# GpSimd's affine rows tile by tile in a four-layer graph-attention kernel

## Chip, core and metric

The kernel runs on one core of a Trainium2 chip. The metric is the device time of one execution in microseconds. Engines are named as in the profile: PE (TensorE, the matrix engine), DVE (VectorE), ACT (ScalarE), POOL (GpSimd), SP (SyncE).

## What is computed

For 16 graphs of 512 nodes with 256 features each, four layers follow one another, each with a residual and a layer norm around it: L0 (graph attention with ELU), L1 (three attention blocks with a feed-forward network each), L2 (graph attention that keeps the 16 largest weights of a row) and L3 (attention with eight heads). The part that the change touches is the gain and shift of the layer norms inside L1:

```python
def layernorm(x, gamma, beta):
    mu = jnp.mean(x, axis=-1, keepdims=True)
    var = jnp.var(x, axis=-1, keepdims=True)
    return (x - mu) * jax.lax.rsqrt(var + EPS) * gamma + beta
...
        h = layernorm(x + agg, g1[l], beta1[l])
        ff = jax.nn.gelu(h @ W1[l] + b1[l], approximate=False) @ W2[l] + b2[l]
        x = layernorm(h + ff, g2[l], beta2[l])
```

## The kernel before

**Tiles and slots.** A graph's 512 nodes are four tiles of 128 rows (NT = 4), and two tiles make a half (HT = 2). Two graphs are in work at a time, in two slots (s = 0, 1), each with its own buffers: T (scores and weights, 128 x 4 x 512), HX, X, X1 and R (128 x 4 x 256), pos0 and pos1 (the mask), XT (features transposed).

**The order.** All engines walk one list, HALF (lines 84 to 140), in which each entry is a stage of one of the slots: "middle" is the slot that is at L0 to L1.1, "ending" the one that is at L1.2 to L3 and "starting" the next graph of the same slot. A list of this kind, a half-batch, is gone through once for each graph, with the two slots taking turns; every engine does its own part of each stage in the order of the list, in a stream written out at build time, and waits on semaphores for the others.

**A norm of L1.** VectorE makes the sum in R, the statistics (L718, L723) and var_eps (L727). GpSimd raises it to the power -0.5 (`rsqrt`, L503). VectorE writes (x - mean) * rstd into HX (`normalize`, L732, one instruction for each tile). Then TensorE transposes HX, and the gain and shift of the transposed features are applied by ScalarE and VectorE as they evacuate them (L972, L775). Apart from that, GpSimd makes the rows with gain and shift for later residuals: `affine` (L506 to L514) multiplies HX of a half by the gain into R (after the attention, stages ha0 and ha1) or X (after the feed-forward, xa0 and xa1), waits for that to land, and adds the shift. After xa1 of L1.0 it also adds a shift to all four tiles of X1 (L547) and then issues the load of the next graph's adjacency (L474). Rows of R are read by L784 (after the feed-forward), rows of X by L745 and L1152, X1 by L803.

**Beside it.** On VectorE the mask goes onto the scores with a row maximum (L648 in L2, L651 in the layers before, both read T and pos), then leaky ReLU (L658, T with T) and the row's bound neg_max (L663). ScalarE takes the exponential (L942) once neg_max is there. TensorE transposes rows of X1 or HX (L1067), and makes the first feed-forward product (L1174) from XT that L972 and L775 have written. L630 evacuates other transposes, L1203 projects queries and keys.

**The stages around the three places that the prediction speaks of.** Place (a): in the list `norm0` of L1.0 is followed by "zs0 mx0" of L2 in the other slot, and a little later by "zs1 exp0" of L2 and "hT0 ha0 sum1" of L1.0. GpSimd has nothing to do for the stages between, so it runs ha0 as soon as norm0 has written HX. Place (b): "f113 xsum0" of L1.0, "sum0" of L2, "xnorm0 xa0" of L1.0, then "norm0 agg1" of L2 (which writes X1; the profile leaves the buffers' numbers out, and X1 stands as X). Place (c): mx0 of L0 beside an ha of L1.2 in the other slot.

Of the kernel before, what the change touches and what calls it, by code (L numbers as in the profile page):

```python
# [9 lines left out]
ALU = mybir.AluOpType  # L10
ACT = mybir.ActivationFunctionType

P = 128
# [44 lines left out]
def build(nc, x, adj, w0, a01, a02, attn_w, attn_b, w1, b1, w2, b2, g1, beta1, g2, beta2,  # L58
          w2g, a2g, wq, wk, wv, wo, out):
    B, N, D = x.shape  # L60
    L, _, F = w1.shape
    NT = N // P
# [4 lines left out]
    HT = NT // 2  # L67
# [89 lines left out]
    with ExitStack() as ctx:  # L157
        def sb(name, shape, dt=F32):
            return ctx.enter_context(nc.sbuf_tensor(name, shape, dt))

        def pair(name, shape, dt=F32):
            return [sb(f"{name}_{s}", shape, dt) for s in range(SLOTS)]
# [4 lines left out]
        def signal(name, events, first=0):  # L167
            return Events([sem(f"{name}_{s}") for s in range(SLOTS)], events, first)
# [18 lines left out]
        beta2_sb = sb("beta2_sb", [P, L, D])  # L187
# [11 lines left out]
        HX = pair("HX", [P, NT, D])  # L199
        X = pair("X", [P, NT, D])  # L200
        X1 = pair("X1", [P, NT, D])
# [125 lines left out]
        affine_half = signal("affine_half", affines)  # L327
        affine_done = signal("affine_done", affines)
        x1_shifted = signal("x1_shifted", [("L1", 1)])

        def hold(eng, name="vector"):
            eng.sem_inc(held[name], 1)
# [27 lines left out]
        def tiles(half):  # L360
            return range(half * HT, (half + 1) * HT)

        def half_rows(half):
            return slice(half * HT, (half + 1) * HT)
# [6 lines left out]
        def walk(it, order, stages):  # L371
            for s, ahead, stage, key in order:
                if stage in stages:
                    stages[stage](s, Batch(it, ahead), key)

        def walk_opening(order, stages, wait_weights):

            left = list(WEIGHTS)
            for s, ahead, stage, key in order:
                if stage in stages:  # L380
                    while key in left:
                        wait_weights(left.pop(0))
                    stages[stage](s, Batch(0, ahead), key)
            for key in left:
                wait_weights(key)
# [85 lines left out]
        @block.gpsimd  # L471
        def _(pool):
            def load_adj(s, it):
                pool.dma_start(pos1[s][:], adj[it.times(SLOTS, s)].rearrange("(t p) j -> p t j", p=P))\  # L474
                    .then_inc(adj_in.sems[s], 16)

            for s in range(SLOTS):
                load_adj(s, Batch(0, 0))
            pool.memset(ident[:], 0.0).then_inc(consts, 1)
            pool.memset(no_diag[:], 1.0).then_inc(consts, 1)  # L480
            pool.memset(minus_half[:], -0.5).then_inc(consts, 1)
            pool.memset(head_rows[:], 1.0).then_inc(consts, 1)
            pool.wait_ge(consts, 4)
            for m, fill_with in ((ident, 1.0), (no_diag, 0.0)):
                pool.affine_select(out=m[:], in_=m[:], compare_op=ALU.not_equal, fill=fill_with, base=0,
                                   pattern=[[-1, P]], channel_multiplier=1).then_inc(consts, 1)

            pool.affine_select(out=head_rows[:], in_=head_rows[:], compare_op=ALU.is_ge, fill=0.0, base=0,
                               pattern=[[1, P]], channel_multiplier=-DK).then_inc(consts, 1)
            pool.wait_ge(consts, N_CONSTS - 1)  # L490
            pool.affine_select(out=head_rows[:], in_=head_rows[:], compare_op=ALU.is_ge, fill=0.0, base=DK - 1,
                               pattern=[[-1, P]], channel_multiplier=DK).then_inc(consts, 1)
            pool.wait_ge(consts, N_CONSTS)

            def wait_weights(key):
                pool.wait_ge(loaded[key], 16 * N_LOADS[key])
                hold(pool, "gpsimd")
                pool.wait_ge(folded[key], N_FOLDED[key])
                hold(pool, "gpsimd")

            def rsqrt(s, it, key, half):
                pool.wait_ge(var_ready.sems[s], var_ready.value(it, key, half))
                pool.tensor_tensor(rstd[s][:, half_rows(half)], var_eps[s][:, half_rows(half)], minus_half[:], ALU.pow)\  # L503
                    .then_inc(rstd_ready.sems[s], 1)

            def affine(s, it, key, half, dst, gain, shift):  # L506
                l = L1K.index(key[:4])
                at = half_rows(half)
                pool.wait_ge(normed.sems[s], normed.value(it, key, half))
                pool.tensor_tensor(dst[:, at, :], HX[s][:, at, :], gain[:, l:l + 1, :].broadcast_to([P, HT, D]), ALU.mult)\  # L510
                    .then_inc(affine_half.sems[s], 1)
                pool.wait_ge(affine_half.sems[s], affine_half.value(it, key, half))
                pool.tensor_tensor(dst[:, at, :], dst[:, at, :], shift[:, l:l + 1, :].broadcast_to([P, HT, D]), ALU.add)\
                    .then_inc(affine_done.sems[s], 1)  # L514

            def after_sum(half):
                def stage(s, it, key):
                    rsqrt(s, it, key + " h" if key in L1K else key, half)
                return stage

            def h_affine(half):
                def stage(s, it, key):
                    if key in L1K:
                        affine(s, it, key + " h", half, R[s], g1_sb, c1_sb)
                return stage

            def after_xsum(half):
                def stage(s, it, key):
                    rsqrt(s, it, key + " x", half)
                return stage  # L530

            def after_x(half):
                def stage(s, it, key):
                    if key == L1K[-1]:
                        rsqrt(s, it, "L1", half)
                return stage

            def x_affine(half):
                def stage(s, it, key):
                    if key == L1K[-1]:  # L540
                        return
                    if key == L1K[0] and half == 0:
                        pool.wait_ge(sent.sems[s], it.times(32, 32))
                        hold(pool, "gpsimd")
                    affine(s, it, key + " x", half, X[s], g2_sb, beta2_sb)
                    if key == L1K[0] and half == 1:
                        pool.tensor_tensor(X1[s][:], X1[s][:], beta2_sb[:, L - 1:L, :].broadcast_to([P, NT, D]), ALU.add)\  # L547
                            .then_inc(x1_shifted.sems[s], 1)
                return stage

            def load_next(s, it, key):
                if it.is_number(PAIRS - 1):
                    return

                pool.wait_ge(max_done.sems[s], max_done.value(it, L1K[-1], NT - 1))
                hold(pool, "gpsimd")
                load_adj(s, it.next())

            stages = {"load": load_next, "sum0": after_sum(0), "sum1": after_sum(1), "ha0": h_affine(0), "ha1": h_affine(1),
                      "xsum0": after_xsum(0), "xsum1": after_xsum(1), "xnorm0": after_x(0), "xnorm1": after_x(1), "xa0": x_affine(0), "xa1": x_affine(1),  # L560
                      "ysum0": after_sum(0), "ysum1": after_sum(1)}
            walk_opening(opening, stages, wait_weights)
            with pool.Fori(0, PAIRS - 1) as it:
                walk(it, to_a, stages)
                walk(it + 1, to_b, stages)
            walk(PAIRS - 1, closing, stages)
# [760 lines left out]
```

## Time and profile before

| what | us |
|---|---|
| runs of the kernel | 3896.2, 3891.89, 3895.77 |
| median | 3895.77 |
| profiled execution | 3898.82 |
| its span, first to last instruction | 3896.9 |

The profile is one execution. Its span lies 1.9 us under that execution's time. A line of a group gives the line of the kernel, engine, operation, written and read buffers with their shapes, how many; behind the bar the busy time in us and the mean in ns of one, and behind the second bar the idle time of the engine before them with what ended it. A line of the timeline gives start and duration in us; where instructions of one kind stand together they are merged, with their count behind an x; in square brackets stands the idle time of the engine before it, and what ended it. PEld is TensorE's loading of weights. GpSimd's durations are rough.

### The profile page before, as it was taken

What the parts mean: (1) busy time and instruction counts of PE and PEld (TensorE: products, weight loads), DVE (VectorE), ACT (ScalarE), POOL (GpSimd) and SP (SyncE); (2) the same over time, 40 slices, a digit from 0 to 9 for tenths busy, and PEclk for the clock granted to TensorE, in tenths of its full rate; (3) what the DMA queues carried; (4) which work ended last, traced back from release to release, by engine and by line L of the source; (5) the groups of instructions that cost most, each with busy time, mean ns of one, the idle gap of its engine ahead of it and who ended that gap; (6) DMA issues with size and microseconds to landing.
All of it is one profiled execution on the core that took longest, in us unless ns stands there. A gap on an engine that the chain in (4) does not pass through costs nothing.

```text
span 3896.9 us, 60670 instructions
## 1 busy us (share of the span) xinstructions
PE 3453.9 (89%) x18816; PEld 2690.3 (69%) x18816; DVE 2408.7 (62%) x6661; ACT 2204.8 (57%) x4383; POOL 695.6 (18%) x684
## 2 busy tenths in 40 slices
PE   6789989898998989989898898989989899898976
PEld 5667767767777677777777677677767777677653
DVE  3366676666657566676666756566666666766554
ACT  2256556565564746556575564746646565565633
POOL 1211121121212111121121211112121121211110
PEclk8799999999999999999999999999999999999988
DMA  5000000000000000000000000000000000000000
GB/s 129 0 1 12 7 12 7 6 6 6 12 7 6 6 6 12 7 12 6 1 12 7 12 7 6 7 7 12 6 12 7 1 12 6 12 7 1 1 6 6
DMA packets 42354, 39.73 MB, mean 10 GB/s; under 512 B 10017, under 2 KB 40993, under 8 KB 42017
## 3 DMA queue, kind: packets, MB, share of 16 engines
q1 hardware_dynamic: 33568, 27.17, 2.4%
q0 software_dynamic: 8448, 8.39, 1.5%
q8 instruction: 172, 2.82, 0.3%
q14 instruction: 166, 1.35, 0.1%
HBM read 35.55 MB, written 8.39 MB: 11 GB/s over the span
## 4 chain that ended last, share of the span: by engine, by line
PE 48%; issue 33%; DVE 8%; ACT 5%; POOL 5%; DVEq 0%; DMA 0%; POOLq 0%; ACTq 0%; SPq 0%
PE acc L1188 7%; PE work L1174 7%; PE acc L1152 6%; PE work L1097 4%; PE acc L1223 4%; PE acc L1254 3%; POOL rstd L503 3%; PE acc L1235 3%; PE work L1203 2%; PE acc L1283 2%; PE work L1067 2%; PE work L1110 2%; ACT PT L1000 2%; PE work L1235 2%; PE work L1138 1%
## 5 line engine op out<-in xcount | busy, mean ns | idle before, releaser
L1174 PE MATMUL work<-XT,w_sb 128*128 128x256 f32 x3072 | 740.6, 389 | 79.6 <-ACT XT L972 60.9
L503 POOL TENSOR_TENSOR rstd<-var_eps,minus_half 128x2 f32<-128x2 f32 x320 | 233.5, 730 | 3027.9 <-DVE var_eps L727 3027.9
L1188 PE MATMUL acc<-w_sb,gT 128*128 128x256 f32 x3072 | 741.3, 389 | 0.0
L1174 PEld LDWEIGHTS work<-XT,w_sb 128*128 128x128 f32 x3072 | 565.6, 192 | 215.5 <-issue 60.1
L1188 PEld LDWEIGHTS acc<-w_sb,gT 128*128 128x128 f32 x3072 | 588.4, 196 | 101.2 <-issue 22.8
L982 ACT ACTIVATE gT<-work,b_sb 128x256 f32<-128x256 f32 x768 | 346.4, 473 | 227.0 <-PE work L1174 222.5
L1152 PE MATMUL acc<-X,PT 128*128 128x256 f32 x1536 | 359.8, 388 | 32.0 <-ACT PT L950 31.3
L1152 PEld LDWEIGHTS acc<-X,PT 128*128 128x128 f32 x1536 | 292.1, 194 | 86.9 <-issue 48.5
L711 DVE COPY PT<-work 128x512 f32<-128x512 f32 x160 | 110.2, 688 | 237.4 <-PE work L1138 234.7
L718 DVE BATCH_NORM_STATS2 stats<-R 128x6 f32<-128x256 f32 x640 | 240.9, 418 | 11.0
L1152 PE MATMUL acc<-V,PT 128*128 128x256 f32 x1024 | 234.7, 382 | 4.0 <-ACT PT L950 3.8
L982 ACT ACT_TABLE_LOAD x183 | 234.8, 1283 | 3.2
L920 ACT ACTIVATE V<-work 128x258 f32<-128x258 f32 (+1 forms) x192 | 74.1, 386 | 282.5 <-PE work L1097 282.5
L651 DVE CUSTOM_DVE_ANT_0 T<-T,pos 128x512 f32<-128x512 f32 x256 | 178.8, 735 | 63.1 <-ACT T L928 63.1
L658 DVE SCALAR_TENSOR_TENSOR T<-T 128x512 f32<-128x512 f32 x320 | 217.2, 684 | 0.0
L1152 PEld LDWEIGHTS acc<-V,PT 128*128 128x128 f32 x1024 | 192.8, 191 | 31.6 <-issue 4.6
L942 ACT ACTIVATE T<-T,neg_max 128x512 f32<-128x512 f32 x256 | 182.2, 713 | 55.2 <-DVE neg_max L663 51.4
L950 ACT ACTIVATE PT<-work 128x512 f32<-128x512 f32 x160 | 94.7, 592 | 207.7 <-PE work L1138 207.7
L1138 PE MATMUL work<-ident,T 128*128 128x128 f32 x1280 | 176.8, 278 | 31.2 <-ACT T L942 18.4
L928 ACT ACTIVATE T<-work,s 128x512 f32<-128x512 f32 x192 | 117.9, 688 | 144.5 <-PE work L1126 144.5
L1138 PEld LDWEIGHTS work<-ident,T 128*128 128x128 f32 x1280 | 152.7, 143 | 62.5 <-ACT T L942 25.0
L1000 ACT ACTIVATE PT<-PT,head_min 128x512 f32<-128x512 f32 x256 | 182.7, 715 | 0.5
(146 smaller groups left out, 6015.0 us busy)
## 6 DMA issues: line engine op xcount, KB each, us to landing
HX<-in_x SPq DMA_DIRECT2D x16, 512.0 KB, 3.9
pos<-in_adj POOLq DMA_DIRECT2D x16, 512.0 KB, 5.5
out<-X SPq DMA_DIRECT2D x32, 256.0 KB, 2.1
w_sb<-in_L_gnn_W SPq DMA_DIRECT2D x6, 1024.0 KB, 7.9
g_sb<-in_L_gnn_g SPq DMA_DIRECT2D x6, 128.0 KB, 4.7
c_sb<-in_L_gnn_beta SPq DMA_DIRECT2D x3, 128.0 KB, 4.3
PT<-in_L_gnn_b SPq DMA_DIRECT2D x3, 128.0 KB, 5.5
beta_sb<-in_L_gnn_beta SPq DMA_DIRECT2D x1, 384.0 KB, 7.7
```

Source lines behind the costliest of these rows:

```text
L503: pool.tensor_tensor(rstd[s][:, half_rows(half)], var_eps[s][:, half_rows(half)], minus_half[:], ALU.pow)\
L651: dve.tensor_tensor_reduce(T[s][:, t, :], T[s][:, t, :], pos[s][:, t, :], 1.0, HIGHEST, ALU.add, ALU.min, neg_row[s][:, t:t + 1]).then_inc ...
L658: dve.scalar_tensor_tensor(T[s][:, t, :], T[s][:, t, :], ALPHA[key], T[s][:, t, :], ALU.mult, ALU.max if key == "L2" else ALU.min).then_in ...
L718: last = dve.bn_stats(stats[s][:, t, :], R[s][:, t, :])
L942: act.activation(to, T[s][:, t, :], ACT.Exp, bias=neg_max[s][:, t:t + 1], scale=1.0 if key == "L2" else -1.0, accum_out=den[s][:, t:t + 1] ...
L982: act.activation(gT[s][:, f, :], u.bank[:, 0:HN], ACT.Gelu, bias=b1_sb[:, l, f:f + 1]).then_inc(u.evacuated, 1)
L1000: act.activation(z, z, ACT.Exp, bias=head_min[s][:, n:n + 1], scale=-1.0, accum_out=den3[s][:, m, half * HT + i, r:r + 1]).then_inc(exp_do ...
L1138: last = pe.transpose(u.bank[:, j * P:(j + 1) * P], T[s][:, t, j * P:(j + 1) * P], ident[:])
L1152: last = pe.matmul(acc[s][half][:, t % HT, :], PT[s][:, j, t * P:(t + 1) * P], src[s][:, j, 0:D], start=(j == 0 and t % HT == 0), stop=(j ...
L1174: last = pe.matmul(u.bank[:, 0:HN], w1_sb[:, l, c, f * P:(f + 1) * P], XT[s][:, c, half * HN:(half + 1) * HN], start=(c == 0), stop=(c == ...
L1188: last = pe.matmul(acc[s][half][:, i, :], gT[s][:, f, i * P:(i + 1) * P], w2_sb[:, l, f, :], start=(f == 0 and i == 0), stop=(f == FC - 1) ...
L1235: last = pe.transpose(use.bank[:, j * P:(j + 1) * P], score_tile(s, n)[:, j * P:(j + 1) * P], ident[:])
```

## The change

In `affine` each of the two instructions over a half (a 128 x 2 x 256 operand, the gain or shift row repeated over the two tiles) becomes one instruction for each of the two tiles, 128 x 256, and the shift of X1 becomes four instructions in place of one. The semaphores are raised by the last instruction of each group; waits and order stay.

```diff
             def affine(s, it, key, half, dst, gain, shift):
                 l = L1K.index(key[:4])
-                at = half_rows(half)
                 pool.wait_ge(normed.sems[s], normed.value(it, key, half))
-                pool.tensor_tensor(dst[:, at, :], HX[s][:, at, :], gain[:, l:l + 1, :].broadcast_to([P, HT, D]), ALU.mult)\
-                    .then_inc(affine_half.sems[s], 1)
+
+                for t in tiles(half):
+                    last = pool.tensor_tensor(dst[:, t, :], HX[s][:, t, :], gain[:, l, :], ALU.mult)
+                last.then_inc(affine_half.sems[s], 1)
                 pool.wait_ge(affine_half.sems[s], affine_half.value(it, key, half))
-                pool.tensor_tensor(dst[:, at, :], dst[:, at, :], shift[:, l:l + 1, :].broadcast_to([P, HT, D]), ALU.add)\
-                    .then_inc(affine_done.sems[s], 1)
+                for t in tiles(half):
+                    last = pool.tensor_tensor(dst[:, t, :], dst[:, t, :], shift[:, l, :], ALU.add)
+                last.then_inc(affine_done.sems[s], 1)
...
                     if key == L1K[0] and half == 1:
-                        pool.tensor_tensor(X1[s][:], X1[s][:], beta2_sb[:, L - 1:L, :].broadcast_to([P, NT, D]), ALU.add)\
-                            .then_inc(x1_shifted.sems[s], 1)
+                        for t in range(NT):
+                            last = pool.tensor_tensor(X1[s][:, t, :], X1[s][:, t, :], beta2_sb[:, L - 1, :], ALU.add)
+                        last.then_inc(x1_shifted.sems[s], 1)
```

## Rows read from the trace of the kernel before

**Rows 1.** The page: busy time, share of the span and instructions of each engine.

```profile
PE 3453.9 (89%) x18816; PEld 2690.3 (69%) x18816; DVE 2408.7 (62%) x6661; ACT 2204.8 (57%) x4383; POOL 695.6 (18%) x684
```

**Rows 2.** Groups of GpSimd by form: busy us, mean ns | idle before, releaser.

```profile
L510 POOL TENSOR_TENSOR R<-HX,g_sb 128x512 f32<-128x512 f32 x96 | 121.9, 1270 | 91.8 <-DVE HX L732 89.3 <-DVE wg_sb L575 2.5
L510 POOL TENSOR_TENSOR X<-HX,g_sb 128x512 f32<-128x512 f32 x64 | 81.4, 1272 | 64.0 <-DVE HX L732 64.0
...
L547 POOL TENSOR_TENSOR X<-X,beta_sb 128x1024 f32<-128x1024 f32 x16 | 37.6, 2349 | 0.0
```

**Rows 3.** Line L513 by source: who waited for it (nothing stands between these two).

```profile
who waited for it (us, times):
busy tenths in 40 slices 0000000000000000000000000000000000000000
```

**Rows 4.** Groups of VectorE by form, in the columns of rows 2.

```profile
L658 DVE SCALAR_TENSOR_TENSOR T<-T 128x512 f32<-128x512 f32 x320 | 217.2, 684 | 0.0
...
L732 DVE TENSOR_SCALAR X<-R,mean_var,rstd 128x256 f32<-128x256 f32 x256 | 123.3, 524 | 38.7 <-POOL rstd L503 37.9
L732 DVE TENSOR_SCALAR HX<-R,mean_var,rstd 128x256 f32<-128x256 f32 x320 | 117.4, 409 | 81.8 <-POOL rstd L503 81.1
...
L648 DVE CUSTOM_DVE_ANT_0 T<-T,pos 128x512 f32<-128x512 f32 x64 | 69.8, 1126 | 11.8 <-ACT T L928 11.8
```

**Rows 5.** Timeline at place (a): start us, us, engine line op, [idle before <-releaser].

```profile
1680.78 1.27 POOL L510 TENSOR_TENSOR R<-HX,g_sb 128x512 f32<-128x512 f32 x1 [0.85 <-DVE HX L732]
1681.09 1.51 DVE L648 CUSTOM_DVE_ANT_0 T<-T,pos 128x512 f32<-128x512 f32 x1 [0.39 <-ACT T L928]
1682.13 1.59 POOL L513 TENSOR_TENSOR R<-R,c_sb 128x512 f32<-128x512 f32 x1
...
1682.53 1.74 DVE L648 CUSTOM_DVE_ANT_0 T<-T,pos 128x512 f32<-128x512 f32 x1
...
1684.27 0.68 DVE L658 SCALAR_TENSOR_TENSOR T<-T 128x512 f32<-128x512 f32 x1
...
1685.01 0.67 DVE L658 SCALAR_TENSOR_TENSOR T<-T 128x512 f32<-128x512 f32 x1
...
1686.57 0.55 ACT L972 ACTIVATE XT<-work,beta1t_sb,g1t_sb 128x256 f32<-128x256 f32 x1
...
1687.35 1.19 PE L1174 MATMUL work<-XT,w_sb 128*128 128x256 f32 x2 [3.27 <-ACT XT L972]
```

**Rows 6.** Timeline at place (b), all engines.

```profile
1720.37 0.73 DVE L732 TENSOR_SCALAR HX<-R,mean_var,rstd 128x256 f32<-128x256 f32 x2
...
1721.29 1.27 POOL L510 TENSOR_TENSOR X<-HX,g_sb 128x512 f32<-128x512 f32 x1
1721.36 2.69 DVE L732 TENSOR_SCALAR X<-R,mean_var,rstd 128x256 f32<-128x256 f32 x2 [0.26 <-POOL rstd L503]
...
1722.63 1.27 POOL L513 TENSOR_TENSOR X<-X,beta_sb 128x512 f32<-128x512 f32 x1
...
1724.11 0.66 PE L1067 MATMUL work<-ident,X 128*128 128x128 f32 x4 [0.56 <-DVE X L732]
...
1731.38 1.10 PE L1203 MATMUL work<-XT,wq_sb 128*128 128x512 f32 x2 [0.56 <-DVE XT L630]
```

**Rows 7.** Timeline at place (c), VectorE and ScalarE.

```profile
1622.67 1.52 DVE L651 CUSTOM_DVE_ANT_0 T<-T,pos 128x512 f32<-128x512 f32 x1
...
1626.01 0.15 DVE L663 SCALAR_TENSOR_TENSOR neg_max<-neg_row 128x1 f32<-128x1 f32 x1
...
1628.15 0.72 ACT L942 ACTIVATE T<-T,neg_max 128x512 f32<-128x512 f32 x1
```

**Rows 8.** Timeline of GpSimd: two instructions that follow without a wait.

```profile
1500.51 1.26 POOL L513 TENSOR_TENSOR X<-X,beta_sb 128x512 f32<-128x512 f32 x1
1501.73 2.35 POOL L547 TENSOR_TENSOR X<-X,beta_sb 128x1024 f32<-128x1024 f32 x1
```

**Rows 9.** Timeline of GpSimd: the reciprocal root that follows an affine soonest.

```profile
1850.77 0.70 POOL L503 TENSOR_TENSOR rstd<-var_eps,minus_half 128x2 f32<-128x2 f32 x1 [0.92 <-DVE var_eps L727]
```

## The prediction

> **What bounds the kernel now.** I read the page first: TensorE is busy for 3453.9 us of the span and GpSimd for 695.6 [rows 1]. GpSimd has room, so what the split costs or brings must come through the engines that stand beside it. Next the groups by line with shapes apart: an affine pass over half a batch (512 columns) takes 1.27 us and the shift of X1 (1024 columns) 2.35 [rows 2]. Two sizes give a line: (2.35 - 1.27) us over 512 columns is 2.11 ns a column, and what is left of 1.27 is 0.19 us for the instruction.
>
> The view by source line says who waits for the affines: nobody [rows 3]. Where an affine waits for somebody, or holds somebody up, is seen in the DVE groups by form [rows 4]. L732 writing X has a mean of 524 ns, but the same operation writing HX takes 409. L648 has a mean of 1126 ns, though a 128x512 pass with nothing beside it takes about 684 (L658 in the same rows). The excess is (1126 - 684) ns x 64 = 28.3 us at L648 and (524 - 409) x 256 = 29.4 us at L732. Some 58 us of VectorE time are thus spent blocked, and the timeline shows by what.
>
> *Place (a)* [rows 5]: L648 starts 0.31 us into GpSimd's first affine pass and takes 1.51 us. It ends at 1682.60, 0.55 us after that pass ended (1682.05). The second L648 starts at 1682.53, behind a GpSimd pass that has waited since 1682.13, and ends at 1684.27, 0.55 us after that one ended (1683.72). GpSimd's second pass is itself stretched to 1.59 us. So whichever engine asked first has the port to the end of its instruction, and then the other that has been waiting gets it, even ahead of an instruction of VectorE that follows without a wait. *Place (b)* [rows 6]: two L732 tiles of X together take 2.69 us, where the two of HX just before took 0.73; they start 0.07 us into one GpSimd pass and end 0.15 us after the next. *Place (c)* [rows 7]: one L651 takes 1.52 us, for a shape that L658 does in 0.68 [rows 4].
>
> How often: the two L648 of (a) lose 0.83 + 1.06 us, and 28.3/1.89 is 15; the pair of (b) loses 1.96 us, and 29.4/1.96 is 15. With 16 batches in the kernel, each place comes once for every batch but one.
>
> TensorE pays at two of them. In (a) the chain is L648, L648, L658, L663, then the two exponentials on ScalarE (L942), then L972, then the first feed-forward matmuls: TensorE idles 3.27 us until L972 [rows 5]. In (b) TensorE idles 0.56 us for X [rows 6]. In (c) nobody does: L663 has the second tile's neg_max at 1626.16, and ScalarE's first exponential there starts at 1628.15 without a wait, so VectorE has 2 us to spare [rows 7].
>
> **The change, part by part.**
>
> *Price of a tile.* No row has 256 columns. By the line it is 0.19 + 256 x 2.11 ns = 0.73 us. Bounds: 0.54 (no cost of the instruction at all) and 0.83 (half of 1.27 plus 0.19 again). I take 0.73, from the two rows that lie nearest. That the gain row is now read plainly and not as a repeated operand isn't shown by any row; these bounds hold it too. Back to back without a wait, an instruction starts 0.04 us before the one ahead has ended [rows 8], so a half needs 0.73 + 0.69 + 0.07 + 0.73 + 0.69 = 2.91 us in place of 2.61 (0.07 is the step from L510 to L513 over the semaphore, rows 5). The shift of X1 needs 2.80 in place of 2.35.
>
> *GpSimd itself.* 160 halves x 2 x 0.19 + 16 x 3 x 0.19 us = 70 us more work. It costs nothing: nobody waits for it [rows 3]; the tightest successor, a reciprocal square root, comes after 0.92 us of idle time behind an affine [rows 9], and 0.30 us of that goes. After the last x affine stands the issue of the next adjacency load; it slips by 0.30 + 0.45 us or so, and its reader is the mask stage, which in the written order comes only after the whole multi-head stage (L3). No wait is added and nothing is moved on any queue; SP's queue is untouched.
>
> *Place (b).* First tile of the gain pass: 1721.29 to 1722.02. L732 has waited since 1721.36, so it goes next and ends 0.15 us later, at 1722.17. GpSimd's second tile runs to about 1722.72, the second L732 ends at 1722.87, in place of 1724.05. TensorE has the rows it needs before its own queue is free at 1723.55 (1724.11 - 0.56). Its idle 0.56 us goes whole: 15 x 0.56 = 8.4 us. What is late next is TensorE's own work.
>
> *Place (a).* First tile 1680.78 to 1681.51; L648 ends 1682.06; second tile to 1682.62; the second L648 ends 1683.17 (1684.27 before). Then the first shift tile (started 1682.69) goes to 1683.72, and L658 comes up against it. No row shows L658 beside an affine. If it is blocked as L648 is, it ends at 1684.27, the last shift tile at 1684.82 and the second L658 at 1685.37; before, that was 1685.68. The second exponential and L972 come 0.3 us earlier, and so does TensorE. If L658 is free, all of it moves with L648: 1.1 us. I take 0.3, since L648 is the nearest row: like L658 it reads its whole tile from SBUF twice over (T and pos there, T and T here). The Trainium skill (SBUF — State Buffer, Who interferes with whom) has it that a VectorE instruction with two SBUF inputs contends with a GpSimd instruction that reads SBUF; by that L658 is blocked and 0.3 stands, by the other reading (a) gives 1.1. Sum here: 15 x 0.3 = 4.5 us. At 0.54 or 0.83 us a tile, four tiles in a row move (a) by some 0.4 us either way, 15 x 0.4 = 6 us; (b) has 0.68 us of slack and doesn't feel it.
>
> *Place (c).* Nothing: at worst L651's partner ends 0.1 us later, under ScalarE's cover; if that cover were gone it would cost 15 x 0.1 us.
>
> *New collisions.* An affine that ends 0.3 us later can catch a VectorE pass that just missed it. That costs at most 0.3 us of VectorE, and only where VectorE is late for TensorE.
>
> Sum: -8.4 - 4.5 = -12.9 us. The profiled execution took 3898.82 us (span 3896.9 plus 1.9), 3 us above the median of the runs, 3895.77; the difference is taken over to the median: 3883.
>
> **The rivals.**
>
> *More (about -25 us, 3871).* L658 isn't blocked: 15 x (1.1 + 0.56) = 24.9 us. For it: L658 names one tile only, and no row has it beside an affine. Against it: L648 and L651, the same size with two operands in SBUF, are both blocked [rows 5, 7].
>
> *Given back (-8 to 0 us, 3888 to 3896).* TensorE arrives earlier and waits at the next place: 7 us after (b) it idles 0.56 us for L630 [rows 6]. If what stands behind that wait doesn't move along, the 8.4 us are lost, and 4.5 are left; if (a) is taken back, 8.4 are left. Against it: L630's chain starts from TensorE's own transposes, so it moves too.
>
> *Slower (about +9 us, 3905).* GpSimd keeps the port over two instructions that follow without a wait: the second tile is already under way when the first ends [rows 8], so VectorE gets no turn between them. Then a pass holds it for 0.73 + 0.69 = 1.42 us and not 1.27. In (a) the chain is 2 x 0.15 later, in (b) too: 15 x 0.6 = 9 us. The place that decides is 1722.02 in (b): who comes next, L732 or the second tile. The Trainium skill (GPSIMD Engine Reference, Instruction dispatch) says that each of GpSimd's cores starts the next instruction as soon as its own share is done, and nothing holds it back; the overlap of 0.04 us agrees, and by that rule the hold may not break and the sum would be +9. Against it: VectorE's two L648 follow each other in the same way, the second started before the first ended, and GpSimd got its turn between them [rows 5].
>
> That the split isn't made in the program is no case: every tile is an instruction of its own.
>
> **How the numbers follow.** A measurement of this kernel tells some 0.2% (8 us) from no change. Forecast 0.47, its own range 3877 to 3889 by the bounds of a tile's price; more 0.11; given back 0.25; slower 0.14; 0.03 for what I have not seen, mostly slower. Faster by over 0.2%: 0.47 + 0.11 less 0.02 for the forecast's edge, 0.56; within: 0.25 and that edge and the low edge of the slower case, 0.29; slower: 0.15. Range: 3869 to 3903 takes in the first three cases and a part of the fourth.
>
> **What would show it.** Right: L732 writing X falls to a pair of about 1.5 us in (b), TensorE's 0.56 us there is gone; L648's pair ends near 1.1 us sooner; L658 grows to over 1 us in (a); TensorE's 3.27 us in (a) shrink to about 3.0; affine tiles at 0.73 with some stretched by VectorE. Wrong: L732's pair in (b) at 2.9 us or more (GpSimd keeps the port), L658 unchanged beside an affine tile (more), or both idle times shrunk with an equal time new elsewhere on TensorE (given back).

## The result, and the profile after

| | us |
|---|---|
| the changed kernel, median of 20 runs (lowest to highest) | 3885.86 (3876.29 to 3908.05) |
| the kernel before, median of 20 runs | 3895.57 (3890.6 to 3902.31) |
| ratio, 95% interval | 0.9979 (0.997 to 0.9989) |
| forecast | 3883.0 (3869 to 3903) |

By the medians the changed kernel is 9.7 us faster, by the ratio 8.2, and its interval goes from 4.3 to 11.7 us; 12.9 were forecast. The profiled execution of the changed kernel is the slowest of its 20 runs, 3908.05 us, so its span says nothing of the gain. It has to be read together with the granted clock. The view of the cores, the changed kernel first and the kernel before second:

```profile
core 0: 3906.1 us, clock 0.941
```

```profile
core 0: 3896.9 us, clock 0.946
```

Span times clock is 3676 us after (3906.1 x 0.941) and 3686 before (3896.9 x 0.946). Over the 20 runs of the changed kernel this product stays between 3672 and 3680, while the spans go from 3874.3 (clock 0.949) to 3906.1 (0.941). The two kernels thus differ by some 10 us of work and waits, and what one run has more than another is almost all clock. The pages agree: TensorE's idle time (span less busy time) fell by 11.4 us, from 443.0 (3896.9 - 3453.9) to 431.6 (3906.1 - 3474.5), while its busy time for the same 18816 records rose by 20.6.

GpSimd's groups by form after the change, in the columns of [rows 2] (`affine` now has its gain pass on L511, its shift pass on L515 and the shift of X1 on L550):

```profile
L511 POOL TENSOR_TENSOR R<-HX,g_sb 128x256 f32<-128x256 f32 x192 | 141.7, 758 | 91.8 <-DVE HX L735 89.3 <-DVE wg_sb L578 2.5
L511 POOL TENSOR_TENSOR X<-HX,g_sb 128x256 f32<-128x256 f32 x128 | 91.2, 733 | 64.0 <-DVE HX L735 64.0
...
L550 POOL TENSOR_TENSOR X<-X,beta_sb 128x256 f32<-128x256 f32 x64 | 44.3, 724 | 0.0
```

A tile that meets nobody takes 0.72 to 0.73 us. Those that write R have a higher mean since some of them are now stretched by VectorE. Who waited for the shift passes, from the view by source line of L515; as in [rows 3], nobody:

```profile
who waited for it (us, times):
busy tenths in 40 slices 0000000000000000000000000000000000000000
```

VectorE's groups by form, against [rows 4] (L735 was L732, L651 was L648):

```profile
L735 DVE TENSOR_SCALAR HX<-R,mean_var,rstd 128x256 f32<-128x256 f32 x320 | 117.4, 409 | 81.8 <-POOL rstd L503 81.1
...
L735 DVE TENSOR_SCALAR X<-R,mean_var,rstd 128x256 f32<-128x256 f32 x256 | 106.0, 456 | 38.7 <-POOL rstd L503 37.9
...
L651 DVE CUSTOM_DVE_ANT_0 T<-T,pos 128x512 f32<-128x512 f32 x64 | 54.1, 881 | 13.1 <-ACT T L931 13.1
```

The mean of L735 writing X fell from 524 to 456 ns, that of the mask pass L651 from 1126 to 881. Place (a), against [rows 5]; merged rows hold both tiles of a pass:

```profile
1685.16 1.86 POOL L511 TENSOR_TENSOR R<-HX,g_sb 128x256 f32<-128x256 f32 x2 [0.85 <-DVE HX L735]
1685.47 0.97 DVE L651 CUSTOM_DVE_ANT_0 T<-T,pos 128x512 f32<-128x512 f32 x1 [0.39 <-ACT T L931]
...
1686.37 1.20 DVE L651 CUSTOM_DVE_ANT_0 T<-T,pos 128x512 f32<-128x512 f32 x1
1687.10 2.19 POOL L515 TENSOR_TENSOR R<-R,c_sb 128x256 f32<-128x256 f32 x2
...
1687.57 1.14 DVE L661 SCALAR_TENSOR_TENSOR T<-T 128x512 f32<-128x512 f32 x1
...
1688.63 0.67 DVE L666 SCALAR_TENSOR_TENSOR neg_max<-neg_row 128x1 f32<-128x1 f32 x1
...
1689.29 0.68 DVE L661 SCALAR_TENSOR_TENSOR T<-T 128x512 f32<-128x512 f32 x1
...
1689.89 0.15 DVE L666 SCALAR_TENSOR_TENSOR neg_max<-neg_row 128x1 f32<-128x1 f32 x1
...
1690.85 0.55 ACT L975 ACTIVATE XT<-work,beta1t_sb,g1t_sb 128x256 f32<-128x256 f32 x1
...
1691.63 0.67 PE L1177 MATMUL work<-XT,w_sb 128*128 128x256 f32 x2 [3.18 <-ACT XT L975]
```

The two mask passes end 2.41 us after the affine began (1687.57 - 1685.16); before it was 3.49 (1684.27 - 1680.78). But the leaky ReLU L661 now takes 1.14 us, and behind it neg_max (L666), a 128x1 pass that takes 0.15 when free, takes 0.67. The second leaky ReLU starts only 4.13 us after the affine began, before 4.23. TensorE starts the feed-forward at 6.47 us, before at 6.57, and its idle time went from 3.27 to 3.18 us. Place (b), against [rows 6]:

```profile
1724.34 3.61 PE L1191 MATMUL acc<-w_sb,gT 128*128 128x256 f32 x16
...
1725.69 1.46 POOL L511 TENSOR_TENSOR X<-HX,g_sb 128x256 f32<-128x256 f32 x2
1725.76 1.54 DVE L735 TENSOR_SCALAR X<-R,mean_var,rstd 128x256 f32<-128x256 f32 x2 [0.26 <-POOL rstd L503]
...
1727.23 1.41 POOL L515 TENSOR_TENSOR X<-X,beta_sb 128x256 f32<-128x256 f32 x2
...
1727.79 0.60 PE L1070 MATMUL work<-ident,X 128*128 128x128 f32 x4
```

The pair of X normalizations takes 1.54 us in place of 2.69. TensorE goes from L1191 straight on to the transposes of X: no idle time stands at that row, where 0.56 us stood. The first instruction of each pair, in a window that ends before the second begins:

```profile
1725.69 0.72 POOL L511 TENSOR_TENSOR X<-HX,g_sb 128x256 f32<-128x256 f32 x1
1725.76 0.81 DVE L735 TENSOR_SCALAR X<-R,mean_var,rstd 128x256 f32<-128x256 f32 x1 [0.26 <-POOL rstd L503]
```

The first L735 ends at 1726.57, 0.16 us behind the first tile, while the pair of tiles goes on to 1727.15.

### The profile page after: what moved, and what is told of

It reads as the page before. It is cut to its first block, busy times and chain, and to the rows that moved or that the text cites. A ratio compares the mean times of both kernels' runs of the same rounds, so it can differ in the third digit from the quotient of the medians.

```text
span 3906.1 us, 61038 instructions
## 1 busy us (share of the span) xinstructions
PE 3474.5 (89%) x18816; PEld 2712.9 (69%) x18816; DVE 2389.8 (61%) x6661; ACT 2203.6 (56%) x4383; POOL 767.7 (20%) x1052
## 4 chain that ended last, share of the span: by engine, by line
PE 62%; issue 22%; ACT 7%; DVE 6%; POOL 3%; DVEq 0%; DMA 0%; POOLq 0%; ACTq 0%; SPq 0%
PE work L1177 14%; PE acc L1191 11%; PE acc L1155 9%; PE work L1100 5%; PE acc L1226 4%; PE acc L1257 3%; PE acc L1238 3%; PE acc L1286 2%; PE work L1070 2%; PE work L1206 2%; POOL rstd L503 2%; PE work L1113 2%; ACT PT L1003 2%; PE work L1141 2%; PE work L1238 2%
## 5 line engine op out<-in xcount | busy, mean ns | idle before, releaser
L1177 PE MATMUL work<-XT,w_sb 128*128 128x256 f32 x3072 | 755.6, 395 | 77.7 <-ACT XT L975 58.7
L1191 PE MATMUL acc<-w_sb,gT 128*128 128x256 f32 x3072 | 737.7, 388 | 0.0
L1177 PEld LDWEIGHTS work<-XT,w_sb 128*128 128x128 f32 x3072 | 578.0, 196 | 216.2 <-issue 58.0
L1191 PEld LDWEIGHTS acc<-w_sb,gT 128*128 128x128 f32 x3072 | 587.3, 195 | 98.8 <-issue 22.7
L661 DVE SCALAR_TENSOR_TENSOR T<-T 128x512 f32<-128x512 f32 x320 | 223.5, 703 | 0.0
L654 DVE CUSTOM_DVE_ANT_0 T<-T,pos 128x512 f32<-128x512 f32 x256 | 180.6, 742 | 68.3 <-ACT T L931 68.2
```

The lines of the kernel that those rows point to most:

```text
L661: dve.scalar_tensor_tensor(T[s][:, t, :], T[s][:, t, :], ALPHA[key], T[s][:, t, :], ALU.mult, ALU.max if key == "L2" else ALU.min).then_in ...
L1177: last = pe.matmul(u.bank[:, 0:HN], w1_sb[:, l, c, f * P:(f + 1) * P], XT[s][:, c, half * HN:(half + 1) * HN], start=(c == 0), stop=(c == ...
L1191: last = pe.matmul(acc[s][half][:, i, :], gT[s][:, f, i * P:(i + 1) * P], w2_sb[:, l, f, :], start=(f == 0 and i == 0), stop=(f == FC - 1) ...
```

## The experiments

Twelve kernels ran, each timed against the kernel before on the same chip. First, parts of the change and other ways to the same end.

**Only X by tiles.**

```diff
-                    affine(s, it, key + " x", half, X[s], g2_sb, beta2_sb)
+                    affine_tiles(s, it, key + " x", half, X[s], g2_sb, beta2_sb)
```

(`affine_tiles` is the changed `affine`, `affine` the old one; the shift of X1 is the old one too.)

> Only the affines that write X go tile by tile (place b); those that write R and the shift of X1 stay whole. Port theory (VectorE's blocked instructions at places a and b carry the whole change): TensorE's 0.56 us ahead of the X transposes is gone, the 3.27 us at (a) stay; 15 x 0.56 = 8.4 us, ratio to the kernel before 0.998. Rival, that (a) carries the change: ratio 1.000. Rival, that only the granted clock moved by chance: ratio anywhere within 0.003 of 1 and span times granted clock as before (about 3686 us).

Measured: 0.9979 (0.9963 to 0.9994), as much as the whole change. TensorE's waits in the kernel before, and then here (waited for: us in total, times, longest):

```profile
PE work L1174 <- ACT XT L972: 60.9, 45, 3.3
...
PE work L1067 <- DVE X L732: 48.5, 34, 7.9
```

```profile
PE work L1186 <- ACT XT L984: 60.9, 45, 3.3
...
PE work L1079 <- DVE X L744: 38.7, 18, 7.9
```

The waits for X lose 9.8 us: the 0.55 us of (b) are gone in all 15 half-batches (8.2 us), and a wait of 1.5 us at another place, some 47 us ahead of (b), comes in 13 half-batches in place of 14. Those of the feed-forward for ScalarE lose nothing. As far as the time can tell, place (b) carries the change; that (a) carries it falls. That only the clock moved falls too: span times clock has a median of 3677 us over these 12 runs and 3685 over the 29 of the kernel before that were timed with them.

**Only R by tiles.** The same edit at `affine(s, it, key + " h", half, R[s], g1_sb, c1_sb)` alone.

> Only the affines that write R go tile by tile (places a and c). By the prediction's sizing (a) gives 0.3 us, 15 x 0.3 = 4.5 us, ratio 0.9988; by the trace of the changed kernel (TensorE's idle time there 3.18 in place of 3.27 us, because the small neg_max pass is blocked as well) 15 x 0.1 = 1.5 us, ratio 0.9996. The 0.56 us at (b) stay. Rival, that (a) carries the change: 0.9975.

Measured: 0.9993 (0.9982 to 1.0004). The time alone does not tell the two sizes apart; the waits do:

```profile
PE work L1186 <- ACT XT L984: 58.6, 45, 3.2
...
PE work L1079 <- DVE X L744: 44.1, 31, 7.9
```

The feed-forward's wait lost 2.3 us, not 4.5: in 14 of the 15 half-batches it is 3.05 to 3.18 us and was 3.15 to 3.28, so 0.1 us each, and in one it is 2.32. The waits for X lost 4.4 us as well, but not at (b), where 0.5 to 0.56 us stand in all 15 half-batches as before: the wait of 1.5 us some 47 us ahead of (b) came in 11 half-batches in place of 14. Its number differs in other runs too; why is not shown.

**GpSimd waits at place (a).** Whole affines as before, and a stage for GpSimd that precedes ha0 in the list:

```diff
+            def after_mx0(s, it, key):
+                if key == "L2":
+                    pool.wait_ge(neg_max_ready.sems[s], neg_max_ready.value(it, key, HT - 1))
+                    hold(pool, "gpsimd")
...
-                      "ysum0": after_sum(0), "ysum1": after_sum(1)}
+                      "ysum0": after_sum(0), "ysum1": after_sum(1),
+                      "mx0": after_mx0}
```

> Affines whole as before; GpSimd waits ahead of the R affine of place (a) until L2's first-half neg_max is there, so nothing of VectorE's mask and leaky-ReLU passes meets it. Port theory: both mask passes fall to 0.69 us, VectorE is 1.9 us earlier, TensorE's 3.27 us shrink to about 1.4: 15 x 1.9 = 28 us, ratio 0.993. Rival, that the gain is given back at the next wait (statistics of the second half, whose reciprocal root may stand 0.3 us behind the later affine): under 10 us, ratio 0.998 or more.

Measured: 0.988 (0.9863 to 0.9897), 46 us. The timeline at (a):

```profile
1662.94 0.69 DVE L654 CUSTOM_DVE_ANT_0 T<-T,pos 128x512 f32<-128x512 f32 x1 [0.39 <-ACT T L934]
...
1663.56 0.69 DVE L654 CUSTOM_DVE_ANT_0 T<-T,pos 128x512 f32<-128x512 f32 x1
...
1664.23 0.68 DVE L664 SCALAR_TENSOR_TENSOR T<-T 128x512 f32<-128x512 f32 x1
...
1665.90 1.27 POOL L510 TENSOR_TENSOR R<-HX,g_sb 128x512 f32<-128x512 f32 x1 [4.12 <-DVE neg_max L669]
...
1667.32 3.04 PE L1180 MATMUL work<-XT,w_sb 128*128 128x256 f32 x13 [1.40 <-ACT XT L978]
```

Both mask passes and the leaky ReLU now take 0.68 to 0.69 us, the affine starts at 1665.90 when they are done, and TensorE idles 1.40 us, as expected by the theory that the two engines take turns at a port. But 15 x 1.87 us is 28, and 46 were gained. The other 18 us were not in the theory. In the two pages they stand as TensorE's busy time: for the same 18816 records it fell from 3453.9 to 3438.2 us, while the idle time fell by 27.8 (443.0 to 415.2). The part on the clock, below, is about them.

**X's affine behind norm0 at place (b).** Whole affines, in another order:

```diff
-        ("ending", "L2", "sum0"), ("middle", "L1.0", "xnorm0 xa0"), ("ending", "L2", "norm0 agg1"),
-        ("middle", "L1.0", "f210 f211"), ("ending", "L3", "xT0"), ("ending", "L2", "sum1"),
+        ("ending", "L2", "sum0"), ("middle", "L1.0", "xnorm0"), ("ending", "L2", "norm0 agg1"),
+        ("middle", "L1.0", "xa0 f210 f211"), ("ending", "L3", "xT0"), ("ending", "L2", "sum1"),
...
+            def after_norm0(s, it, key):
+                if key == "L2":
+                    pool.wait_ge(normed.sems[s], normed.value(it, key, 0))
+                    hold(pool, "gpsimd")
```

> Affines whole as before; the X affine of place (b) stands behind L2's norm0 in GpSimd's order and waits for it. Port theory: the pair of X normalizations falls from 2.69 to 0.73 us, TensorE's 0.56 us there is gone: 15 x 0.56 = 8.4 us, ratio 0.998, the same as with tiles in e1. Rival, that smaller instructions as such help (not the port): no gain, ratio 1.000.

Measured: 0.9972 (0.9953 to 0.9992). At (b):

```profile
1709.25 0.74 DVE L738 TENSOR_SCALAR X<-R,mean_var,rstd 128x256 f32<-128x256 f32 x2 [0.26 <-POOL rstd L503]
...
1710.33 1.27 POOL L510 TENSOR_TENSOR X<-HX,g_sb 128x512 f32<-128x512 f32 x1 [1.12 <-DVE X L738]
...
1711.28 0.60 PE L1073 MATMUL work<-ident,X 128*128 128x128 f32 x4
```

The pair takes 0.74 us, whole affines and all, and TensorE does not wait. It is the meeting with GpSimd's passes that cost time, not the size of the instructions. TensorE is only free at its own time: the ratio is the changed kernel's within the interval, so that 0.74 us bought more than 1.54 isn't shown.

**Both orders.** The last two edits together.

> Affines whole; the wait of place (a) and the new order of place (b) together. Port theory: both idle times of TensorE shrink as in the two single runs, (a) to 1.40 us and (b) to none; the gains add: 0.988 x 0.9978, ratio 0.986 (some 55 us). Clock theory beside it: the clock is no longer granted at its lower level behind (a) and the runs lie close together, within 10 us. Rival, that the two gains share a cover: ratio 0.988 as with the wait alone.

Measured: 0.9871 (0.9853 to 0.989), 3844.18 us (3838.53 to 3850.91), the fastest of all and clear of both kernels. Its interval holds the sum of the two gains as well as the wait alone, so the time does not settle whether they add fully. TensorE's idle time does: it fell by 27.8 us with the wait, by 9.2 with the order (443.0 to 433.8) and by 37.2 with both (to 405.8).

**Pieces of 128 columns.** Whole X1 shift; each half in eight instructions:

```diff
+                pieces = [(t, slice(c * P, (c + 1) * P)) for t in tiles(half) for c in range(DC)]
+                for t, at in pieces:
+                    last = pool.tensor_tensor(dst[:, t, at], HX[s][:, t, at], gain[:, l, at], ALU.mult)
+                last.then_inc(affine_half.sems[s], 1)
...
+                for t, at in pieces:
+                    last = pool.tensor_tensor(dst[:, t, at], dst[:, t, at], shift[:, l, at], ALU.add)
+                last.then_inc(affine_done.sems[s], 1)
```

> Affines in pieces of 128 columns (eight instructions for a half), shift of X1 whole. Port theory: a blocked pass of VectorE waits for one piece of about 0.46 us, of which 0.19 is hidden behind VectorE's own turn; at (a) VectorE ends 0.7 to 0.9 us earlier than before, TensorE's idle time there is 2.4 to 2.6 us, at (b) none; ratio 0.995 or a little less. Rival, that 0.19 us for each further instruction and the more frequent turns eat it up: idle time at (a) 3.2 us or more, ratio 0.998 as with two tiles.

Measured: 0.9919 (0.9901 to 0.9936), clear of the 0.995 that was expected; at (a) TensorE idles 2.36 us, as expected. TensorE's idle time fell by 25.5 us (443.0 to 417.5) and its busy time by 12.3 (3453.9 to 3441.6), so here too a part of the gain is not waits. The four gain pieces and VectorE there:

```profile
1661.04 3.04 POOL L511 TENSOR_TENSOR R<-HX,g_sb 128x128 f32<-128x128 f32 x4 [0.85 <-DVE HX L734]
1661.34 0.69 DVE L650 CUSTOM_DVE_ANT_0 T<-T,pos 128x512 f32<-128x512 f32 x1 [0.39 <-ACT T L930]
...
1661.97 0.93 DVE L650 CUSTOM_DVE_ANT_0 T<-T,pos 128x512 f32<-128x512 f32 x1
...
1662.90 0.86 DVE L660 SCALAR_TENSOR_TENSOR T<-T 128x512 f32<-128x512 f32 x1
...
1663.69 0.41 DVE L665 SCALAR_TENSOR_TENSOR neg_max<-neg_row 128x1 f32<-128x1 f32 x1
```

VectorE's passes take 0.69, 0.93 and 0.86 us where the changed kernel has 0.97, 1.20 and 1.14, and neg_max 0.41 for 0.67: the shorter the piece, the shorter the block. GpSimd pays with 3.04 us for a gain pass of 1.27, and nobody waits for it.

**Tiles and the wait at (a).** The changed kernel with `after_mx0`.

> The changed kernel (tile by tile) with the wait of place (a) added. Port theory: (a) is free by the wait, (b) by the tiles: ratio to the kernel before 0.986, the same as with whole instructions in a new order. Rival, that the affine, which now starts later and takes 0.3 us longer, holds up the reciprocal root of the second half (0.24 us of idle time ahead of it with whole instructions): up to 0.1 us a half-batch on VectorE, ratio 0.987.

Measured: 0.9877 (0.9859 to 0.9896), like whole affines in both orders, and by the time alone like the wait without tiles (0.988). TensorE's idle time is 405.8 us, as in both orders, and 415.2 with the wait alone: by that the tiles still give what they gave at (b).

**Only the shift of X1.** The last part of the diff alone.

> Only the shift of X1 goes tile by tile. Both theories: nothing waits for it and no VectorE pass meets it, ratio 1.000 within 0.002; GpSimd's busy time grows by 16 x 0.55 us (four tiles of 0.73 in place of 2.35).

Measured: 1.0001 (0.9988 to 1.0014), as expected; GpSimd's busy time went from 695.6 to 702.2 us.

**The clock behind place (a).** The kernel before, by windows: us, then busy us and count for PE, PEld, DVE, ACT and POOL, then the granted clock. First one half-batch, its idle stretch and what follows; then another:

```profile
1449.90:1453.20 3.30, 0.03 (x2) 0.04 (x1) 3.27 (x12) 2.22 (x6) 0.00 (x0) 1.00 0.00 0
1453.20:1456.60 3.40, 3.40 (x16) 2.82 (x16) 1.57 (x7) 2.48 (x4) 1.44 (x2) 1.00 0.03 5
1684.10:1687.10 3.00, 0.00 (x0) 0.00 (x0) 2.97 (x12) 1.99 (x5) 0.00 (x0) 1.00 0.00 0
1687.30:1690.50 3.20, 3.15 (x8) 2.55 (x9) 1.63 (x7) 1.59 (x2) 1.19 (x2) 0.50 0.00 0
```

TensorE idles alike in both. (The trace has two records for each of these matmuls, as the 12 matmuls put in below stand there as 24; the counts are of records.) In the first case the clock stays at its upper level (2.4 GHz) and 16 matmuls fit into the next 3.4 us; in the second it falls to half (1.2 GHz) and 8 matmuls take 3.2. All 15 idle stretches at (a) are 3.15 to 3.28 us long here; in the 3.3 us behind them the clock was below its upper level in 5 of the 15. In the profiled run of the changed kernel, its slowest, it was so in 13 of 15 (idle for 3.06 to 3.19 us, one 2.32); with the wait at (a), idle for 1.3 to 1.4 us, in none; the same holds where the new order or the tiles come on top of the wait. To see what this costs, TensorE was given matmuls that nobody reads, ahead of its wait at (a):

```diff
+                    if key == L1K[0] and half == 0 and quarter == 0:
+                        pe.wait_ge(acc_evacuated[0].sems[s], acc_evacuated[0].value(it, key + " ffn") - 1)
+                        for n in range(24):
+                            pe.matmul(acc[s][0][:, 0, 0:P], ident[:], ident[:], start=True, stop=True, skip_group_check=True)
```

> The kernel before, with 24 matmuls of 128x128 that nobody reads put on TensorE ahead of its wait at place (a); VectorE and ScalarE have the same work and the same waits. Clock theory (the time that the wait costs beyond its own length, and the spread between runs, is the lower clock granted behind TensorE's idle 3.27 us): no low stretch behind (a), 27 to 50 us of low clock fewer, half of that in time: 13 to 25 us, ratio 0.9935 to 0.9965, and runs that lie closer together than the kernel before's. Rival, that the low stretches there cost nothing or come from something else: ratio 1.000, or slower where the extra matmuls end late.

Measured: 1.0043 (1.0029 to 1.0057). The experiment was mis-sized: the 24 matmuls put 5.2 us between the transposes and the feed-forward (1688.07 to 1693.27 in the half-batch of (a)), not the 3.27 they were to fill, and hold TensorE up. Behind them the clock was at its upper level every time. Beside it the changed kernel:

> The changed kernel with the same 24 matmuls. Port theory with the clock out of the way: what is left between this and the run with matmuls in the kernel before is 15 x (0.56 + 0.10) = 9.9 us, ratio of the two 0.9975; against the kernel before 0.991 to 0.994. Rival, that the change gained through the clock alone: both runs alike.

Measured: 1.001 (0.9997 to 1.0024), outside the 0.991 to 0.994 that was expected, since the matmuls hold TensorE up here as well; against the run with the same matmuls in the kernel before it is 0.9967 (1.001/1.0043), where 0.9975 was expected. Both were run again with 12 matmuls in place of 24.

> The kernel before with 12 idle matmuls of 128x128 at place (a), which the trace of the run with 24 puts at 2.6 us, inside the 3.27 us (24 took 5.2 us and held TensorE up by 1.9 us). Clock theory: no low stretch behind (a); the profile of before has 41 us of low clock in the 14 us around that place over 16 batches, runs without a fall there 13, so 27 us fewer and 14 us of time: ratio 0.9965, runs closer together. Rival, that the low stretches there cost nothing: ratio 1.000.

Measured: 0.9964 (0.9948 to 0.998). TensorE at (a), and the clock in the added matmuls and behind them:

```profile
1679.25 2.84 PE L1169 MATMUL acc<-ident 128*128 128x128 f32 x24
1682.69 0.67 PE L1178 MATMUL work<-XT,w_sb 128*128 128x256 f32 x2 [0.59 <-ACT XT L972]
```

```profile
1679.30:1682.10 2.80, 2.79 (x26) 2.60 (x24) 2.80 (x11) 1.65 (x5) 0.00 (x0) 1.00 0.00 0
1682.70:1686.10 3.40, 3.40 (x16) 2.81 (x16) 1.56 (x7) 2.46 (x4) 1.46 (x2) 1.00 0.00 0
```

The feed-forward still waits for ScalarE, now 0.59 us behind the added matmuls, and starts 6.57 us after the affine (1676.12 to 1682.69), as before: VectorE's and ScalarE's chain is as late as it was. The clock stays up here and behind the added matmuls of every other half-batch, and by the ratio 14 us are gone: that is the price of the idle time over and above its length. That the runs would lie closer together was expected and is not clear: 15 us apart in 9 runs (3871.44 to 3886.89), and the kernel before 21 in the 14 timed with them.

> The changed kernel with the same 12 matmuls. Port theory with the clock's part taken out: 15 x (0.56 + 0.10) = 9.9 us less than the run with 12 matmuls in the kernel before, ratio of the two 0.9975, against the kernel before 0.994. Rival, that the change gained through the clock alone: both runs alike.

Measured: 0.9918 (0.9902 to 0.9935). Against the run with 12 matmuls in the kernel before, the changed kernel is 0.9954 (0.9918/0.9964): its gain does not come through the clock behind (a), as it is there when that clock is held up in both. The size is less clear. The two profiled spans, 3876.9 and 3866.2, differ by 10.7 us, near the 9.9 expected; the medians, 3885.04 and 3864.97, by 20. Span times clock differs by 10 us in the medians of all runs (3691 and 3681), and the median clock is 0.951 and 0.953, so the rest shows as clock elsewhere than behind (a); what moved it stays open.

## Why the prediction was right, and where it was not

- **Price of a tile**: 0.73 us was taken from the line through two sizes, 0.72 to 0.73 was measured. The pieces of 128 columns have a median of 0.455 us by source line, where the line gives 0.46.
- **Place (b)**: right as worked out. L735 got its turn between two tiles, the pair took 1.54 us (1.51 forecast) and the 0.56 us went. Only X by tiles gave the whole change, and whole affines in another order gave the same, each within its interval.
- **Place (a)**: the one step that failed, by its size: 0.3 us a half-batch was forecast, 0.10 was measured, 15 x 0.10 = 1.5 us for 4.5. Up to the first leaky ReLU each step came within 0.1 us of the working (the two mask passes at 2.41 for 2.39 us, the first L661 at 3.55 for 3.49). L661 is blocked, as taken, so the rival "more" falls. After that the working let neg_max pass freely and the second L661 wait for the last shift tile. In the trace it is neg_max (L666, 128x1) that waits, since it comes first and reads neg_row twice from SBUF: it ends at 1689.30, with the last shift tile (1687.10 + 2.19 = 1689.29), and the second L661 runs only then. The Trainium skill (SBUF — State Buffer, Who interferes with whom) has it that a VectorE instruction with two SBUF inputs contends with a GpSimd instruction that reads SBUF; the trace agrees for a pass of one column too, 0.67 us for 0.15.
- **Sum**: 8.4 + 1.5 = 9.9 us against 9.7 measured; with the mis-sized term it was 12.9, a little outside the interval of 4.3 to 11.7. That the mended sum comes within 0.2 us is closer than the noise allows to claim.
- **Place (c)** and **GpSimd's own work**: nothing, as forecast. At (c) the pair of mask passes (now L654) ends 3.90 us after the affine began, 3.77 before, and ScalarE's first exponential still starts there without a wait. GpSimd is 72 us busier (767.7 for 695.6; 70 forecast), and nobody waits for it.
- **Slower**: GpSimd does not keep the port over two instructions that follow without a wait. In (b) the first tile ended at 1726.41 (1725.69 + 0.72) and the first L735 at 1726.57 (1725.76 + 0.81), while GpSimd's second tile was under way until 1727.15 (1725.69 + 1.46); had the two tiles kept the port, this L735 could not have ended before 1727.15. The Trainium skill (GPSIMD Engine Reference, Instruction dispatch) has each of GpSimd's cores start the next instruction as soon as its own share of the last one is done; in this trace the tiles do follow each other without a gap, and VectorE gets its turn between them all the same.
- **Given back**: did not happen at (b). What was gained there is in the time, and TensorE's waits for L630 are 41.1 us before and 41.2 after.
- **The clock**: the working took an idle microsecond of TensorE for a microsecond. At (b) that was enough; at (a) it is not: the run with the wait gained 46 us for 28 of idle time.

## What to carry to other kernels

Where GpSimd runs beside VectorE, look for VectorE groups whose mean lies above the same shape elsewhere: the excess, divided by the loss at one place, told here how often they meet (15 times, as the trace has it). Smaller GpSimd instructions shorten each block, but a chain of several passes meets one of them each time, small passes too; work that nobody waits for is better held back until the chain is through, which gave six times as much here (0.9871 against 0.9979), a part of it through the clock. What counts is the idle time of the engine that sets the end, not the blocked time: of VectorE's 58 us the changed kernel turned 10 into time.

## What was not expected of the hardware

- TensorE's idle 3.27 us at (a) costs more than its length. Behind it the granted clock was 0.50 in some half-batches and 1.00 in others with the same idle time; filling all but 0.59 us of it with matmuls, with everything else as late as before, gave 0.9964. Where the idle time was cut to 1.40 us, the clock fell behind it in none of 15 half-batches, and the gain was 46 us for 28 of idle time.
- The changed kernel's runs spread over 32 us, those of the kernel before over 12 in the same count and over 17 to 23 in the counts of 14 to 29 beside the experiments; those with the wait at (a) over 8 to 12, in 4 or 5 runs each. How often the clock falls behind (a) is perhaps a part of it (13 of 15 in the slowest run of the changed kernel), but the run with 24 matmuls spread over 27 us without the idle time, so not all; the cause stays open.
- A 128x1 pass of VectorE with two operands in SBUF waits for a GpSimd tile as a 128x512 one does: 0.67 us for 0.15.
